# The depthwise convolution of q, and of half of v in five tiles, moved from TensorE to VectorE

### Which function is being tuned?

```python
x  = L0_attn_x                       # (4, 4096, 1024) float32
h  = layernorm(x)
c  = einsum('btd,cd->btc', h, W_qkv).transpose(0, 2, 1)          # 3072 channels
c  = conv_general_dilated(c, conv_w, (1,), [(3, 0)], feature_group_count=3072)   # 4 taps per channel
q, k, v = split(silu(c).transpose(0, 2, 1), [1024, 2048])        # 16 heads of 64
q, k    = l2norm(q) / 8, l2norm(k)
S  = S * exp(g_t) + k_t (v_t * beta_t)^T                         # the state, step by step
o  = rms_norm(q_t S) * silu(W_z h)
x  = x + o @ W_out.T
x  = x + ffn(layernorm(x))           # complex linear layer, its weight unfolded from two small tensors
```

### Which lines change?

The four taps of all q blocks, and of the odd v blocks in state-only tiles, are computed in float32. ScalarE writes the block times its last tap from PSUM into a new float32 buffer `s_cy` (two of them), beside the copy to `s_pre` that it already makes; VectorE adds the three other taps in place, one after the other; SiLU reads the buffer. Those blocks need no diagonal matrices and no PSUM bank for the convolution. In state-only tiles SyncE issues four of k's eight transposes during the projections of k, and the other four later among those of v. The first four x tiles, the first weights and the constants for the structured layer are loaded earlier. Some SiLUs are put later in ScalarE's order.

```diff
+    def on_v(self, u, cc):
+        return cc < 8 or (not self.own(u) and cc >= V_ and cc % 2 == 1)
...
-    dg = sb("s_diag", [128, 24, 512])
+    dg = sb("s_diag", [128, 16, 512])
+    cy = [sb(f"s_cy{i}", [128, TT], F32) for i in range(2)]
...
         def conv(u, cc):                      # TensorE
             i = p.dpos[(u, cc)]
+            if p.on_v(u, cc):
+                return
...
         def pre_copy(u, cc):                  # ScalarE
...
             act.copy(out=pre[:, i % NB, 3:515], in_=pR[p.bank[(u, cc)]]).then_inc(sem("a_pre"), 1)
+            if p.on_v(u, cc):
+                scaled(u, cc)
+
+        def scaled(u, cc):
+            n = p.vpos[(u, cc)]
+            if n == 0:
+                act.wait_ge(sem("c_cw"), 16)
+            if n >= 2:
+                act.wait_ge(sem("a_silu"), p.silu(*p.vuses[n - 2]))
+            act.activation(out=cy[n % 2], in_=pR[p.bank[(u, cc)]], func=AF.Copy,
+                           scale=cw[:, cc, 3:4]).then_inc(sem("a_y"), 1)
+
+        def convolved(u, cc):
+            if p.on_v(u, cc):
+                act.wait_ge(sem("v_conv"), 3 * p.vpos[(u, cc)] + 3)
+                return cy[p.vpos[(u, cc)] % 2]
+            act.wait_ge(sem("pe_conv"), p.cdone[p.dpos[(u, cc)]][1])
+            return pR[p.bank[("conv", u, cc)]]
...
+        def conv(u, cc):                      # VectorE
+            i, n = p.dpos[(u, cc)], p.vpos[(u, cc)]
+            dve.wait_ge(sem("a_y"), n + 1)
+            dve.wait_ge(sem("v_halo"), i // 2 + 1)
+            if p.own_halo(u, cc):
+                dve.wait_ge(sem("v_ownhalo"), cc + 1)
+            for tap in range(3):
+                if tap > 0:
+                    dve.wait_ge(sem("v_conv"), 3 * n + tap)
+                dve.scalar_tensor_tensor(out=cy[n % 2], in0=pre[:, i % NB, tap:tap + 512],
+                                         scalar=cw[:, cc, tap:tap + 1], in1=cy[n % 2], op0=ALU.mult,
+                                         op1=ALU.add).then_inc(sem("v_conv"), 1)
...
         # SyncE
-        const("c_g1", fg1, d_g1)              # were behind w_keep and the next x loads
-        const("c_g2", fg2, d_g2)
-        const("c_gsel", fsel, d_gsel)
+        const("c_g", fg1, d_g1)               # now ahead of them
+        const("c_g", fg2, d_g2)
+        const("c_g", fsel, d_gsel)
...
                 weights(u, K_ + j)
+                if not p.own(u) and j >= 4:
+                    k_turn(u, j - 4)
             if not p.own(u):
                 for i in range(8):
-                    k_turn(u, i)
                     weights(u, V_ + i)
                     if i >= 1:
                         v_turn(u, i - 1)
-                    if i in (1, 3):
+                    if i >= 4:
+                        k_turn(u, i)
+                    if i in (1, 4):
...
-    nc.sync.dma_start(out=xa[0], in_=d_x[0:128, :]).then_inc(sem("x0"), 16)
+    for m in range(4):
+        nc.sync.dma_start(out=xhomes[m], in_=xrow(m)).then_inc(sem(f"x{m}"), 16)
     nc.gpsimd.dma_start(out=i128b, in_=d_i128).then_inc(sem("c_i128b"), 16)
+    nc.gpsimd.dma_start(out=wab.rearrange("p a b -> p (a b)"), in_=d_wab).then_inc(sem("c_wab"), 16)
+    nc.gpsimd.dma_start(out=wr[0], in_=d_w[K_]).then_inc(sem("wload32_0"), 16)
```

More of the change, by code:

```diff
@@ L141, in __init__ @@
         self.kept_all = [(f"wkeep{sl}", 16 * nst[sl]) for sl in range(NW)]
+        self.cdone, self.vpos, npe = [], {}, 0
+        for u, cc in self.duses:
+            if self.on_v(u, cc):
+                self.vpos[(u, cc)] = len(self.vpos)
+                self.cdone.append(("v_conv", 3 * len(self.vpos)))
+            else:
+                npe += 1
+                self.cdone.append(("pe_conv", npe))
+        self.vuses = list(self.vpos)
         self.diags = []
         for u, cc in self.duses:
-            if cc not in self.diags:
+            if not self.on_v(u, cc) and cc not in self.diags:
                 self.diags.append(cc)
@@ L396, in proj @@
                 ps = ring((u, cc), "a_z", 8 * p.o(u) + cc - Z_ + 1)
+            elif p.on_v(u, cc):
+                ps = ring((u, cc), "a_y", p.vpos[(u, cc)] + 1)
             else:
@@ L405, in conv @@
             i = p.dpos[(u, cc)]
+            if p.on_v(u, cc):
+                return
             pe.wait_ge(sem(p.evac[(u, cc)][0]), p.evac[(u, cc)][1])
             pe.wait_ge(sem("v_halo"), i // 2 + 1)
-            if p.own_halo(u, cc):
-                pe.wait_ge(sem("v_ownhalo"), cc + 1)
             if i < 8 or u <= NPRE:
@@ L413, in conv @@
             for tap in range(4):
-                ins = pe.matmul(ps, dg[:, cc, chunk(tap)], pre[:, i % NB, tap:tap + 512],
+                ins = pe.matmul(ps, dg[:, cc - 8, chunk(tap)], pre[:, i % NB, tap:tap + 512],
                                 start=(tap == 0), stop=(tap == 3))
@@ L530, in sums @@
             if g == 0:
-                pe.wait_ge(sem("c_bones"), 16)
-                pe.wait_ge(sem("c_bonesq"), 16)
+                pe.wait_ge(sem("c_bones"), 32)
             both("a_r", 2 * g + 1)
@@ L793, in pre_copy @@
             if i >= NB:
-                act.wait_ge(sem("pe_conv"), i - NB + 1)
+                act.wait_ge(sem(p.cdone[i - NB][0]), p.cdone[i - NB][1])
                 act.wait_ge(sem("v_keephalo"), (i - NB) // 2 + 1)
             act.copy(out=pre[:, i % NB, 3:515], in_=pR[p.bank[(u, cc)]]).then_inc(sem("a_pre"), 1)
+            if p.on_v(u, cc):
[14 more added lines that the diff above has]
+            return pR[p.bank[("conv", u, cc)]]
         def silu_k(u, j):
             i, k = p.dpos[(u, K_ + j)], 8 * u + j
-            act.wait_ge(sem("pe_conv"), i + 1)
+            src = convolved(u, K_ + j)
             if u > 0:
@@ L805, in silu_k @@
                 act.wait_ge(sem("a_ksq"), k - 7)
-            act.activation(out=kp[:, j, :], in_=pR[p.bank[("conv", u, K_ + j)]],
+            act.activation(out=kp[:, j, :], in_=src,
                            func=AF.Silu).then_inc(sem("a_silu"), 1)
@@ L813, in silu_v @@
         def silu_v(u, j):
-            i, a = p.dpos[(u, V_ + j)], 8 * u + j
-            act.wait_ge(sem("pe_conv"), i + 1)
+            a = 8 * u + j
+            src = convolved(u, V_ + j)
             if a >= 2:
                 act.wait_ge(sem(f"vturn{(a - 2) % NR}"), 16 * ((a - 2) // NR + 1))
-            act.activation(out=vp[a % 2], in_=pR[p.bank[("conv", u, V_ + j)]],
+            act.activation(out=vp[a % 2], in_=src,
                            func=AF.Silu).then_inc(sem("a_silu"), 1)
         def silu_q(u, j):
-            i, k = p.dpos[(u, Q_ + j)], 8 * p.o(u) + j
-            act.wait_ge(sem("pe_conv"), i + 1)
+            k = 8 * p.o(u) + j
+            src = convolved(u, Q_ + j)
             if k >= NR:
@@ L827, in silu_q @@
                 act.wait_ge(sem("a_qsq"), (k - NR) // 2 + 1)
-            act.activation(out=qp[:, k % NR, :], in_=pR[p.bank[("conv", u, Q_ + j)]],
+            act.activation(out=qp[:, k % NR, :], in_=src,
                            func=AF.Silu).then_inc(sem("a_silu"), 1)
@@ L975, in scalar_program @@
                 silu_v(u, 0)
-                silu_v(u, 1)
                 pre_copy(u, V_ + 3)
@@ L979, in scalar_program @@
                     unfold(7)
+                silu_v(u, 1)
                 silu_v(u, 2)
+                pre_copy(u, V_ + 5)
                 silu_v(u, 3)
-                pre_copy(u, V_ + 5)
                 silu_v(u, 4)
+                pre_copy(u, V_ + 7)
                 silu_v(u, 5)
-                pre_copy(u, V_ + 7)
                 silu_v(u, 6)
@@ L1006, in scalar_program @@
                 silu_z(u, a)
-                silu_q(u, a)
                 pre_copy(u, Q_ + b)
@@ L1012, in scalar_program @@
                     square(u, a - 2)
+                silu_q(u, a)
                 silu_v(u, b)
@@ L1016, in scalar_program @@
                 silu_z(u, b)
-                silu_q(u, b)
                 if k > 0:
                     square(u, b - 2)
+                silu_q(u, b)
         u = NT - 1
@@ L1068, in diag @@
                     dve.wait_ge(sem("c_cw"), 16)
-                dve.tensor_tensor(out=dg[:, cc, :].rearrange("p (a b) -> p a b", a=4),
+                dve.tensor_tensor(out=dg[:, cc - 8, :].rearrange("p (a b) -> p a b", a=4),
                                   in0=i128f[:, None, :].broadcast_to([128, 4, 128]),
@@ L1087, in halo_in @@
             if i >= NB:
-                dve.wait_ge(sem("pe_conv"), i - NB + 2)
+                for name, val in p.cdone[i - NB:i - NB + 2]:
+                    dve.wait_ge(sem(name), val)
                 dve.wait_ge(sem("v_keephalo"), i // 2 - NB // 2 + 1)
@@ L1113, in pre_copy @@
             if i >= NB:
-                dve.wait_ge(sem("pe_conv"), i - NB + 1)
+                dve.wait_ge(sem(p.cdone[i - NB][0]), p.cdone[i - NB][1])
                 dve.wait_ge(sem("v_keephalo"), (i - NB) // 2 + 1)
@@ L1125, in own_halo @@
                             in_=pR[p.bank[("halo", cc)]][:, 1:4]).then_inc(sem("v_ownhalo"), 1)
+        def conv(u, cc):
```

(29 more changed lines are left out.)

### What did one profiled run look like?

One profiled execution on the slowest core, in us unless ns is written; L12 is line 12 of the kernel. 1 busy time (PEld: TensorE's weight loads), 2 busy tenths in 40 slices (PEclk: granted clock), 3 DMA queues, 4 the chain that ended last, 5 costly groups with the idle time before them and its releaser, 6 DMA issues.

```text
span 807.7 us, 16650 instructions; the slowest of 8 cores (760.7 to 807.7 us)
## 1 busy us (share of the span) xinstructions
PE 675.9 (84%) x4562; PEld 304.6 (38%) x4562; DVE 408.0 (51%) x871; ACT 358.4 (44%) x566; POOL 116.7 (14%) x198
## 2 busy tenths in 40 slices
PE   0779699599699699288989989997998999997576
PEld 0434244244244244133444434443443444443222
DVE  3457226126227227025477555677555366764375
ACT  2426156056156156036565766255446725654100
POOL 3110000000000001003343331032023112221000
PEclk9989899889899989789999999998999999998779
DMA  6996964973953956997999849284664727255013
GB/s 156 245 185 110 253 141 94 230 144 90 240 143 88 241 136 136 147 206 135 188 205 219 202 115 207 59 172 93 157 161 121 195 60 142 35 134 192 0 29 128
DMA packets 157425, 119.87 MB, mean 148 GB/s; under 512 B 120076, under 2 KB 121374, under 8 KB 157328
## 3 DMA queue, kind: packets, MB, share of 16 engines
q1 hardware_dynamic: 146384, 103.19, 55.2%
q0 software_dynamic: 10944, 15.53, 12.4%
HBM read 87.51 MB, written 15.32 MB: 127 GB/s over the span
## 4 chain that ended last, share of the span: by engine, by line
PE 52%; SPq 12%; DMA 11%; issue 9%; ACT 7%; DVE 7%; DVEq 1%; ACTq 0%; POOLq 0%
PE pRG L400 23%; PE pRG L414 11%; PE pRG L547 5%; PE pRG L580 5%; DMA s_vt<-s_v 4%; SPq L1781 3%; SPq L1790 3%; SPq L1801 2%; SPq L1751 2%; DMA s_w<-wcat 2%; DMA s_rr<-gsel 2%; PE pO L498 1%; ACT L818 1%; DMA s_kt<-s_k 1%; PE pG L442 1%
## 5 line engine op out<-in xcount | busy, mean ns | idle before, releaser
L400 PE MATMUL pRG<-s_lnxT,s_w 128*128 128x512 bf16 x1408 | 347.3, 392 | 2.7 <-ACT s_v L818 2.3
L400 PEld LDWEIGHTS pRG<-s_lnxT,s_w 128*128 128x128 bf16 x1408 | 131.5, 100 | 158.2 <-issue 22.2
L414 PE MATMUL pRG<-s_pre,s_diag 128*128 128x512 bf16 x608 | 161.9, 389 | 20.8 <-DVE s_pre L1117 7.3
L1117 DVE CAST s_pre<-pRG 128x512 bf16<-128x512 f32 x76 | 52.6, 692 | 127.0 <-PE pRG L400 126.6
L818 ACT ACTIVATE s_v<-pRG 128x512 bf16<-128x512 f32 x64 | 37.8, 597 | 134.5 <-DMA s_vt<-s_v 130.2
L414 PEld LDWEIGHTS pRG<-s_pre,s_diag 128*128 128x128 bf16 x608 | 56.6, 100 | 90.8 <-issue 35.0
L1226 DVE TENSOR_TENSOR s_kt<-s_kt,s_ekT 128x512 bf16<-128x512 bf16 x64 | 42.2, 687 | 80.3 <-DMA s_kt<-s_k 79.8
L796 ACT CAST s_pre<-pRG 128x512 bf16<-128x512 f32 x76 | 44.3, 583 | 70.0 <-PE pRG L400 70.0
L498 PE MATMUL pO<-s_vt,s_kt 128*64 128x64 bf16 x512 | 21.1, 206 | 50.5 <-DMA s_vt<-s_v 46.2
L806 ACT ACTIVATE s_k<-pRG 128x512 bf16<-128x512 f32 x64 | 38.1, 596 | 37.1 <-PE pRG L414 36.4
L580 PE MATMUL pRG<-s_wbig,s_ln2T 128*128 128x512 bf16 x192 | 47.2, 404 | 7.6 <-DVE s_x L1311 4.9
(11 more groups left out here) (130 smaller groups left out, 738.8 us busy)
## 6 DMA issues: line engine op xcount, KB each, us to landing
s_w<-wscr SPq DMA_DIRECT2D x144, 256.0 KB, 3.2
s_x<-x SPq DMA_DIRECT2D x24, 512.0 KB, 6.1
s_xa<-x SPq DMA_DIRECT2D x20, 512.0 KB, 6.0
s_w<-wcat POOLq DMA_DIRECT2D x32, 256.0 KB, 7.1
wscr<-s_w SPq DMA_DIRECT2D x32, 256.0 KB, 6.0
y<-s_x SPq DMA_DIRECT2D x12, 512.0 KB, 2.9
s_eb<-escr POOLq DMA_DIRECT2D x12, 256.0 KB, 6.2
s_wout<-woutd POOLq DMA_DIRECT2D x8, 256.0 KB, 5.2
```

Source lines behind the costliest of these rows:

```text
L400: ins = pe.matmul(ps, wr[i % NW][:, chunk(dc)], lnxT[u % 2][:, dc, :], start=(dc == 0), stop=(dc == 7))
L414: ins = pe.matmul(ps, dg[:, cc, chunk(tap)], pre[:, i % NB, tap:tap + 512], start=(tap == 0), stop=(tap == 3))
L1117: dve.tensor_copy(out=pre[:, i % NB, 3:515], in_=pR[p.bank[(u, cc)]]).then_inc(sem("v_pre"), 1)
```

### How fast was the old version?

| | before |
|---|---|
| time, median of 3 runs | 809.63 us (805.38 to 864.22) |
| profiled execution: its own time | 809.41 us |
| its span, slowest core (an odd one) | 807.7 us |
| odd cores, spans | 802.2 to 807.7 us |
| even cores, spans | 760.7 to 771.6 us |
| TensorE busy, slowest core | 675.9 us (84%) |
| VectorE busy | 408.0 us (51%) |
| ScalarE busy | 358.4 us (44%) |
| GpSimd busy | 116.7 us (14%) |

### What did the forecast say?

The prediction took TensorE to bound the slowest core, with 52% of its chain of waits. Gains of 18 us (q), 18 (v and transposes) and 8 (first loads) made 44: 809.6 - 44 = 766 us, range 738 to 798.

### What happened to the run time?

Change in run time: +3.1%.

The changed kernel takes 836.08 us (median of 4 runs, 831.96 to 839.07) against 809.69 us before: a ratio of 1.031, 95% interval 1.0273 to 1.0346. It is slower. (Runs in which the cores of a die were clocked lower are left out of all ratios.)

A forecast was written before the change was run, and what follows sets the result against it.

The forecast's parts named there:

- Both engines keep slack, so most of it should hide: On the slowest core, VectorE's added 91 us on 408 busy and ScalarE's 26 on 358 would mostly hide.
- 8 us for new waits on VectorE: The rest of the 26 us from 24 q convolutions, not counted as gain because new waits on VectorE would take it.
- q's convolutions off TensorE: In stretches that TensorE bounds, 24 convolutions at 1.07 us would free 26 us, of which 18 counted.
- VectorE's price of 691 ns a tap: Each float32 pass on VectorE was sized by a 512-wide float32 addition; three passes for 44 convolutions make 91 us.
- v and the transposes: In state-only tiles, 20 v convolutions (21 us) and 46 us of transpose waits would together give 18 us.
- the first loads: At the start, about 15 us of the chain wait on the last small constant; loading it earlier saves perhaps 8 us.
- The strongest way to the other side: VectorE works in order; if its dependent passes delay copies TensorE waits for, all 91 us stand on the path: 857 us.
- The chance given to a slower kernel: For the whole kernel: 0.08 slower, against 0.80 faster by over 2% and 0.12 within 2%.

### Why was the prediction wrong?

The forecast was 766 us (738 to 798), a gain of 44; measured were 836.08 us, a loss of 26. The cause is the time that q's three taps take on VectorE in the output tiles. With q alone put back on TensorE the even cores return from 811.2 us to 766.7 and the odd ones from 830.7 to 801.1; with only one of the three taps left on VectorE, and every other part of the change in place, the even cores come to 759.9 and the odd ones to 804.3.

**The step that failed: "Both engines keep slack, so most of it should hide".** It was read from VectorE's 408 us over the whole span, 51%. That average holds state-only tiles and stretches that cost nothing. In the second part of an output tile (v, q and z blocks beside attention, normalisation and the previous tile's output) VectorE was busy 52.8 of 78.1 us. Of its other 25.3 us, 22.8 went into waits for results of TensorE and ScalarE, the largest these (total us, times, longest):

```profile
DVE s_x L1346 <- PE pRG L580: 9.6, 8, 2.5
DVE s_og L1291 <- ACT s_osq L900: 7.8, 5, 2.3
DVE s_Sx L1261 <- PE pO L498: 2.9, 3, 1.5
```

These gaps stand at fixed places in VectorE's order, and only part of them could take up work put elsewhere in it. With one tap, 5 us of added work fitted; the full 13.1 us made the part 11.0 us longer, and TensorE's waits for VectorE there rose from 5.8 to 16.0 us. In the three output tiles of an odd core all waits of TensorE together rose from 47 to 48 us to 85 to 89, where the sum had set aside 8 us for new waits on VectorE. The profile had a sign of it: TensorE already waited for VectorE's copies into the convolution's buffers, 7.3 us over the slowest core, 3.7 us at once.

**q's convolutions off TensorE, counted as a gain of 18 of their 26 us.** The change of place lost 29.6 us on the odd cores and 44.5 on the even ones, by the run with q alone put back. That TensorE bounds the output tiles was read from 46.87 busy of 50 us. It was near the limit, but VectorE had room for only about 5 us more in the second part of a tile. When the four matmuls of each q block were run again on TensorE beside VectorE's taps, an output tile between two others went from 152.9 to 153.6 us: there TensorE's relief was worth 0.7 us.

**VectorE's price of 691 ns a tap.** A tap took 772 ns in the mean (737 at least, 751 in the median), 102 us in all instead of 91. This is a small error beside the first.

**v and the transposes 18 us, the first loads 8 us.** The moves alone, with all convolutions on TensorE, gave 0.9896 of the time before (0.9852 to 0.9941), 4.2 us on the odd cores in the profiled executions, and v's taps on top made 1.0 us of difference. The wait for v's transposes did fall, from 46.2 to 29.0 us, but 20.4 us of waits for x's transposes came in its place. With the moves alone the first tile of these cores was over 5.5 us earlier, and the four state-only tiles behind it took 254.2 us instead of 252.1, so the gain lies in the first tile. Whether the loads or the moved transposes gave it there was not tried.

**The strongest way to the other side**, all 91 us of passes on the path and 857 us, named the right mechanism, passes that delay what TensorE waits for. It overshot, as part of the taps does hide: v's 60 taps, 46 us at the mean of 772 ns, cost about 1 us where q's were not on VectorE. The chance given to a slower kernel, 0.08, was far too small: it deserved a look at VectorE's line in the one stretch in which the taps were to go.

How much the place of the taps matters stays open. With the taps put behind the copies and scores that TensorE waits for, and all the work kept, the kernel took 1.0263 of the time before (1.0212 to 1.0314), and TensorE's waits for VectorE and ScalarE only changed their names (58.9 us in four kinds of wait, 59.9 in the changed kernel). But that order also made ScalarE load function tables six times more in an output tile, 7.7 us, half of it right ahead of the decays that TensorE came to wait for. What is shown is that the taps' amount, in the order that the change gave them, is the loss; that no order could hide more of it is not shown.

The Trainium skill (Perfetto Trace Analysis, section Identifying the Most-Contended Engine) calls the engine with the highest occupancy the most contended, to be improved first, but doesn't take a matmul's busy share as the measure for TensorE; it names MFU (the share of peak arithmetic) and the busy share of the weight loads. The weight loads stood in the profile before at 304.6 of 807.7 us, 38%, below VectorE's 51%. The outcome agrees with the warning: the engine with 84% by its matmuls was relieved (675.9 us busy before, 654.8 after, slowest core), and the kernel became slower.

### What carries over to other kernels?

Slack is read in the stretch in which the new work will stand, not from the whole span, and idle time of an engine that works in order is not all usable: here 25.3 us of it took in 5 us of new work, while 13 us lengthened the stretch by 11. TensorE was at 93% of an output tile, and VectorE fed it several times in each group of blocks; there, moving a convolution of 1.07 us from TensorE to 2.3 us on VectorE was a loss, although the averages said 84% and 51%. A quick test is to keep the plumbing and leave out part of the moved work: if the time comes back, it is the amount in that order that costs, and not the handing over.

### What did the hardware show that was not expected?

The waits cost TensorE twice. In the second part of the output tile it was busy 71.24 us before and after, although six convolutions were gone, as the granted clock was 0.90 instead of 0.98, that is, more of the time at the lower of its two levels (1.2 and 2.4 GHz). In the timeline eight 512-wide matmuls took 1.90 us ahead of an idle gap of 4.07 us, and 3.03 us soon after it. The windows of these two groups (the clock is the third number from the end):

```profile
361.99:363.89 1.90, 1.90 (x12) 0.69 (x8) 1.90 (x3) 1.57 (x3) 1.90 (x3) 1.00 0.92 160
371.81:374.84 3.03, 3.03 (x14) 1.05 (x12) 2.72 (x7) 0.86 (x1) 0.00 (x0) 0.62 0.98 290
```

The Trainium skill (TensorE: Matmul & The Clock Gate, section What's actually happening) describes the throttled state as the default and activity as what releases it; the two rows agree with that. With one tap of q in place of three, TensorE's same matmuls in this part were busy 67.90 us at a clock of 0.96. So of the 10.9 us between one tap and three, some 3.3 are the slower clock and the rest is waiting. How much of the loss would be left at full clock was not tried.

A two-operand pass with float32 operands costs VectorE about twice as much for each element as a bf16 one: 0.75 us for 512 elements of a tap against 0.69 us for the product of 1024 bf16 elements (`s_eb`, median 686 ns after). The Trainium skill (VectorE: DVE Perf Modes, section What auto-detection actually checks) has two-source operations go at double rate only if every tensor is 16 bits wide; the rows agree.

ScalarE's copy from PSUM with a scale took 693 ns into float32 and 584 ns, without one, into bf16. The scale and the width were not tried apart.
